# First pair of a DLRM tower: six tables split in a row, comparisons behind them, masked rows in SBUF

## What was changed

In the first pair, VectorE compares the ids of tables 0 to 2 between the first splits as before, then masks and subtracts tables 3 to 8 without comparisons between them (the subtraction of a table comes behind the masking of the next), and then compares the ids of tables 3 to 8. The masked rows, which lay in a pair of PSUM banks (`p_gram`), alternate between two places in SBUF, in `h1` and `w2s`. ScalarE copies the high bits of all nine tables before it keeps most of the selected rows, and TensorE's selections stand otherwise between its turns. A memset writes 32 partitions of the PSUM banks.

```diff
     if first:
-        starts = [0] + [FIRST + p * (SEL - FIRST) // (NQ - 1) for p in range(NQ)]
+        starts = [0, FIRST] + [FIRST + p * (SEL - FIRST) // (NQ - 2) for p in range(NQ - 1)]
         return range(starts[q], starts[q + 1])
...
-        masked = p_pair.rearrange("p b (c d) -> p (b c) d", d=D)
+        masked = [t.rearrange("p m s -> p (m s)").rearrange("p (c d) -> p c d", c=VC) for t in (h1, w2s)]
...
-                nc.scalar.activation(high[k][0:VP, :, :], masked[0:VP, :, :], ACT.Copy).then_inc(s_high, 1)
+                nc.scalar.activation(high[k][0:VP, :, :], masked[k % 2][0:VP, :, :], ACT.Copy).then_inc(s_high, 1)
...
                         for k in selections(q, first, second):
-                            if k + 2 < SEL:
-                                high_bits(k + 2)
-                            keep_selected(i, k, first)
+                            if k > 0:
+                                keep_selected(i, k, first)
...
-            for k in range(2):
+            for k in range(SEL):
                 high_bits(k)
+                if k == 1:
+                    keep_selected(0, 0, first=True)
...
                 dve.wait_ge(s_table[k], 32)
-                if k > 0:
-
-                    dve.wait_ge(s_low, k)
+                if k >= 2:
+
+                    dve.wait_ge(s_high, k - 1)
+                    dve.wait_ge(s_low, k - 1)
                 raw = piece[k % STAGES]
-                nc.vector.tensor_scalar(masked[0:VP, :, :].bitcast(I32), raw[0:VP, :, :].bitcast(I32),
+                nc.vector.tensor_scalar(masked[k % 2][0:VP, :, :].bitcast(I32), raw[0:VP, :, :].bitcast(I32),
                                         HIGH, None, ALU.bitwise_and).then_inc(s_masked, 1)
...
                 dve.wait_ge(s_masked, k + 1)
-                dve.wait_ge(s_high, k + 1)
                 raw = piece[k % STAGES]
-                nc.vector.tensor_tensor(low[k][0:VP, :, :], raw[0:VP, :, :], masked[0:VP, :, :],
+                nc.vector.tensor_tensor(low[k][0:VP, :, :], raw[0:VP, :, :], masked[k % 2][0:VP, :, :],
                                         ALU.subtract).then_inc(s_low, 1)
...
             nc.vector.memset(ident[:, :], 0.0).then_inc(s_zero, 1)
+
+            nc.vector.memset(p_pair[32:64, :, :], 0.0)
...
             for k in range(SEL):
                 split_high(k)
-                if k + 1 < SEL:
+                if k + 1 < RING:
                     make_onehot(0, 0, k + 1, first=True)
-                split_low(k)
+                if k >= RING:
+                    split_low(k - 1)
+                if k + 1 < RING or k + 1 == SEL:
+                    split_low(k)
+            for k in range(RING, SEL):
+                make_onehot(0, 0, k, first=True)
```

## What the kernel has to compute

```python
e = jnp.stack([tbl_0[ids[:, 0]], ..., tbl_25[ids[:, 25]]], axis=1)        # 2048 x 26 x 128
combined = jnp.concatenate([dense[:, None, :], e], axis=1)                # 2048 x 27 x 128
interactions = jnp.einsum('bfd,bgd->bfg', combined, combined)
z = jnp.concatenate([dense, interactions[:, IU0, IU1]], axis=1)           # 128 + 351
h = jnp.concatenate([z, dense], axis=1)                                   # 607
h = jnp.maximum(h @ W_top1 + b_top1, 0.0)                                 # 512
h = jnp.maximum(h @ W_top2 + b_top2, 0.0)                                 # 256
y = h @ W_top3
```

## Where the time went without the edit

| | before |
|---|---|
| median of 3 runs | 381.02 us (380.72 to 381.64) |
| profiled execution | 379.66 us, span 377.5 us |
| TensorE busy (matmul) | 337.7 us, 89% |
| GpSimd busy | 258.4 us, 68% |
| VectorE busy | 208.0 us, 55% |
| ScalarE busy | 161.4 us, 43% |
| moved by DMA | 43.88 MB, mean 116 GB/s |

### Its profile

The page is one execution under the profiler, slowest core; times in us unless marked ns, Lnnn a source line. Parts: engine busy times, 40 slices in busy tenths (PEclk is TensorE's granted clock), DMA queues, the critical chain, the costliest instruction groups (busy, mean ns, idle before and its releaser), DMA issues.

```text
span 377.5 us, 9717 instructions
## 1 busy us (share of the span) xinstructions
PE 337.7 (89%) x3968; PEld 310.0 (82%) x3968; DVE 208.0 (55%) x156; ACT 161.4 (43%) x314; POOL 258.4 (68%) x278
## 2 busy tenths in 40 slices
PE   0556879879998999989998999999998999899996
PEld 0556779777898989988898989898898989898795
DVE  4999879251367645572458535654458436741122
ACT  1235455741238522563238422662338422744310
POOL 5777777777777777777777777777777777773000
PEclk9978699996999999999999999999999999999999
DMA  7995745964253633365244624264244324251230
GB/s 195 262 305 164 203 144 97 256 163 127 57 103 78 175 100 71 87 134 159 56 101 87 197 63 86 70 147 144 56 101 93 88 56 87 66 118 37 38 61 20
DMA packets 66212, 43.88 MB, mean 116 GB/s; under 512 B 51698, under 2 KB 56393, under 8 KB 66061
## 3 DMA queue, kind: packets, MB, share of 16 engines
q1 hardware_dynamic: 55924, 25.48, 27.4%
q0 software_dynamic: 8704, 17.84, 18.4%
q10 hardware_dynamic: 1560, 0.24, 0.4%
HBM read 37.78 MB, written 5.76 MB: 115 GB/s over the span
## 4 chain that ended last, share of the span: by engine, by line
PE 79%; DVE 9%; issue 5%; DMA 3%; ACT 3%; ACTq 1%; SPq 0%; DVEq 0%
PE p_sel L379 34%; PE p_gram L401 15%; PE p_mlp L422 10%; PE p_turn L353 7%; PE p_mlp L459 6%; PE p_mlp L416 3%; DVE onehot L672 3%; DVE low L651 3%; DVE p_gram L642 3%; ACT feats L569 2%; PE p_mlp L471 1%; DMA ids_all<-in_ids_t 1%; DMA square<-prods 1%; DMA pairs<-square 1%; PE p_gram L459 1%
## 5 line engine op out<-in xcount | busy, mean ns | idle before, releaser
L325 POOL DMA_INDIRECT rows<-in_table,index x272 | 257.7, 948 | 84.8 <-issue 80.2
L672 DVE TENSOR_TENSOR onehot<-ids_all,p_rows 128x2048 fp32r<-128x2048 int32 x72 | 163.1, 2282 | 45.4 <-PE p_sel L379 38.9
L379 PE MATMUL p_sel<-onehot,high 125*128 125x256 f32 x576 | 151.8, 301 | 31.4 <-DVE low L651 23.4
L379 PE MATMUL p_sel<-onehot,low 125*128 125x256 f32 x576 | 145.4, 289 | 0.0
L379 PEld LDWEIGHTS p_sel<-onehot,high 125*128 125x128 f32 x576 | 113.7, 197 | 36.0 <-issue 28.6
L379 PEld LDWEIGHTS p_sel<-onehot,low 125*128 125x128 f32 x576 | 114.1, 198 | 0.3
L546 ACT ACTIVATE feats<-p_turn 128x512 f32<-128x512 f32 (+1 forms) x80 | 81.0, 1013 | 49.2 <-PE p_turn L353 44.9
L584 ACT ACTIVATE prods<-p_gram 118x416 f32<-118x416 f32 x64 | 33.5, 524 | 86.0 <-PE p_gram L401 78.0
L401 PEld LDWEIGHTS p_gram<-feats 128*54 128x54 f32 x2048 | 55.6, 131 | 14.0 <-issue 11.5
L401 PE MATMUL p_gram<-feats 128*54 128x52 f32 x2048 | 61.2, 216 | 1.4 <-ACT feats L546 1.4
L569 ACT ACTIVATE feats<-p_sel 128x128 f32<-128x128 f32 x144 | 45.0, 448 | 34.0 <-PE p_sel L379 33.7
(11 more groups left out here) (29 smaller groups left out, 87.2 us busy)
## 6 DMA issues: line engine op xcount, KB each, us to landing
ids_all<-in_ids_t SPq DMA_DIRECT2D x25, 256.0 KB, 4.2
square<-prods SPq DMA_DIRECT2D x62, 87.8 KB
rows<-in_table,index POOLq DMA_INDIRECT x272
prods<-in_table SPq DMA_DIRECT2D x9, 448.0 KB
pairs<-square SPq DMA_DIRECT2D x14, 117.0 KB
ids_all<-in_ids_t SPq DMA_DIRECT2D x1, 1152.0 KB
dense<-in_x_t SPq DMA_DIRECT2D x1, 896.0 KB, 6.3
ids_all<-in_ids_t SPq DMA_DIRECT2D x6, 128.0 KB
```

What stands on the lines that cost most here:

```text
L325: pool.indirect_dma_start(out=rows[a][:, f, :], out_offset=None, in_=tables[f], in_offset=bass.IndirectOffsetOnAxis(ap=index[:, (2 * i + a ...
L379: mm = pe.matmul(p_sel[bank][:, half * PAIR:half * PAIR + PAIR], part[k][0:VP, c, :], hot, start=(c == 0 and part is high), stop=(c == VC ...
L672: nc.vector.tensor_tensor(onehot[k % RING][:, :, :], at, of, ALU.is_equal).then_inc(s_onehot, 1)
```

## Timing with the edit

The kernel now needs 1.1% more time.

The changed kernel takes 385.38 us (median of 10 runs, 383.32 to 389.47) where the kernel before took 381.07 us on the same chip (379.73 to 382.71): 4.3 us more, ratio 1.0107 with a 95% interval of 1.0073 to 1.0140. The profiled execution took 384.0 us, its span is 382.2 us (before: 377.5 us).

What follows compares the result with a forecast made beforehand. Table loads were to hold VectorE: ninth table at 36 us, splits to 39.5, six comparisons to 52.8, last selection at 52.9 instead of 48.9 us; 3.6 of those 4 us reach the end: 384.6 us, range 380.3 to 388.0.

Steps and rivals of the forecast that it cites:

- a shift of TensorE's last selection reaches the end almost whole: First pair's last selection, on TensorE: starts near 52.9 us instead of 48.9, 4 us later; 3.6 us reach the end.
- the loads can't keep the pace: Table loads into three staging places: VectorE needs a table every 2.45 us or sooner; the ninth comes at an estimated 36 us.
- the bytes over the queue's rate: Load queue: about 7.25 MB until the ninth table's end take 24.5 us, near 30 with the gathers' share; not before 32 us.
- the step from 32 to 36 us: Ninth table's load: estimated at 36 us because each refill waits for a subtraction now standing behind the next table's masking.
- VectorE's work stays 42 us: VectorE in the first pair: no work removed, nine tables of comparison 2.2, masking 1.23 and subtraction 1.22 us sum to 42 us.
- the way to the other side: VectorE's front: tables land in time and SBUF masking costs half of 1.23 us; kernel at 375 us; faster had chance 0.18.
- TensorE's last selection starts when the last comparison ends: End of the first pair: six comparisons end near 52.8 us, TensorE's last selection starts near 52.9 us.
- the wait on ScalarE that is gone: VectorE in the first pair: the change takes away its one wait on ScalarE, 1.2 us.
- The rival that the SBUF places cost time through GpSimd: Rival theory of the experiments: masked rows in SBUF cost time themselves, GpSimd's gathers being longer; no chance given.
- TensorE's low clock behind its idle stretch: Rival theory of the experiments, TensorE's late selections: a third of the loss at most; no chance given.

## Afterwards

### Why the prediction was right

The main cause, shown: the comparisons between the splits had covered the refill of the three staging places. With six of them moved behind the last subtraction, VectorE waited 9.5 us for table loads, and did 13.3 us of comparisons after them. The kernel took 385.38 us, 4.3 us more than before (384.6 us were forecast). With only the masked rows moved to SBUF and the comparisons left where they were, it took 377.15 us; with the changed order but six staging places and a later load of the second pair's ids it took 378.15 us. How much of this last gain is the places' and how much the later load's stays open: with the load moved alone and three places the kernel took 382.13 us.

- The forecast that a shift of TensorE's last selection reaches the end almost whole held: the selection ended 4.2 us later, the median rose by 4.3 us (3.6 was forecast), and TensorE's two waits at 65 and 86 us show the same 4.2 us on the way. It isn't a rule of this kernel: with the SBUF places alone the selection ended 5.3 us earlier, and 3.0 us of that were left at 83 us.
- The forecast that the loads can't keep the pace held, with its size: the ninth table was put at 36 us and landed at 35.7 us. That it came so close is partly luck, for the bytes over the queue's rate gave only a bound (not before 32 us), and the step from 32 to 36 us was estimated. The reason given for that step, that a place is released only behind the next table's masking, counted: with each subtraction directly behind its own masking, and the same bytes, the ninth masking began at 34.31 us in place of 35.69 us and the kernel took 382.16 us. No run with these bytes broke the bound; with six places and 1152 KB of ids taken out from ahead of it, the ninth table was masked at 29.80 us. Two readings behind the bound were off: before the change the DMA engines were over 90% busy from 5 to 29 us with a dip to 70 to 90% near 18 us, not to 31 us, and 296 GB/s was the queue's mean while busy, not its best (single slices of 1.25 us moved up to 406 GB/s, all queues together).
- The forecast that VectorE's work stays 42 us was wrong. A masking from SBUF to SBUF took 0.73 us on average, not 1.23 us, 4.5 us less in nine. It was named as the way to the other side, and half of that way came true, but the other half, tables landing in time, did not: a cheaper masking between two waits for loads gains nothing as long as the next table lands no earlier.
- The forecast that TensorE's last selection starts when the last comparison ends was wrong by 1.0 us. TensorE had idled 15.3 us and ran its first two late selections in 5.80 us in place of 3.83 us, so the last one ended 3.4 us behind VectorE, against 2.4 us before. With TensorE kept busy in the gap 3.4 us became 2.25 us.

Point for point against the time of before: 9.5 us of waits for tables, less 4.5 us of cheaper masking, less 1.2 us for the wait on ScalarE that is gone, less 0.7 us of overlaps and starts (all rounded), make VectorE's last work for the first pair end 3.2 us later (51.84 against 48.63 us); TensorE adds 1.0 us to 4.2 us. Two errors of the forecast cancelled: the comparisons ended 1.0 us earlier than forecast (51.84 against 52.8 us), mostly through the cheaper maskings and overlaps behind the last landing, and TensorE took 1.0 us longer. So the forecast of 384.6 us came close partly by luck.

The rival that the SBUF places cost time through GpSimd fell: its gathers were longer in the kernel with the SBUF places alone too, which was faster by 4.6 us. TensorE's low clock behind its idle stretch is a minor part: with TensorE kept busy the kernel still took 384.03 us.

### What to carry to other kernels

Work between two uses of a small ring of buffers can be what hides the refill; before it is moved away, compare the time from release to landing with the time that the rest of the loop still takes, and look at which instruction releases the place. Two parts of a change can have opposite worth: here one part alone gained 4.6 us and the other lost 8.2 us on top of it (medians). A gain in an engine's work counts only where that engine doesn't wait for something else right behind it.

### What the runs showed of the hardware

GpSimd's gathers became longer while VectorE worked from SBUF alone. GpSimd's timeline of the changed kernel (start us, us, instruction, idle before):

```profile
33.50 0.94 POOL L325 DMA_INDIRECT rows<-in_table,index  x1 [0.30 <-issue]
34.74 1.75 POOL L325 DMA_INDIRECT rows<-in_table,index  x1 [0.30 <-issue]
36.80 1.53 POOL L325 DMA_INDIRECT rows<-in_table,index  x1 [0.30 <-issue]
38.64 0.94 POOL L325 DMA_INDIRECT rows<-in_table,index  x1 [0.31 <-issue]
```

Here the long ones fall together with maskings and subtractions (34.1 to 38.7 us); the one at 36.80 us ran beside subtractions alone, and beside the comparisons, which read one operand from PSUM, they take 0.94 us again. With the masked rows in PSUM none took over 0.95 us from 5 us on. The last gather began at 347.0 us in place of 343.1 us. TensorE's waits name no gathered rows in either kernel, so no cost of it shows there; with the SBUF places alone TensorE waited for them once, 0.5 us. The Trainium skill ("SBUF — State Buffer", section "SBUF: two separate sides") says that VectorE and GpSimd share one pair of SBUF ports, held by one of them for a whole instruction: by an operation of VectorE in a two-port mode, and, against GpSimd work that reads SBUF, also by one with two SBUF inputs. These rows agree with it, as far as the long ones stand beside such operations and the others don't.
